# GpSimd makes a quarter of the one-hot tiles in the counting loop of a radix sort

### What is the reference?

```python
edge_index = jnp.stack([src, dst])
x = _layernorm(x + _L0_gnn_ref(x, edge_index, edge_weight, L0_gnn_W_l, L0_gnn_b_l, L0_gnn_W_r), axis=-1)
x = _layernorm(x + _L1_gnn_ref(x, edge_index, edge_type_16, L1_gnn_W1, L1_gnn_root1, L1_gnn_bias1, L1_gnn_W2, L1_gnn_root2, L1_gnn_bias2), axis=-1)
x = _layernorm(x + _L2_gnn_ref(x, edge_index, L2_gnn_W, L2_gnn_b), axis=-1)
x = _layernorm(x + _L3_gnn_ref(x, edge_index, L3_gnn_W1, L3_gnn_b1, L3_gnn_W2, L3_gnn_att_src, L3_gnn_att_dst, L3_gnn_b2), axis=-1)
```

```python
summed = jax.ops.segment_sum(msgs, dst, num_segments=num_nodes)
```

### What was edited?

In the low pass the tiles of the last column of each round (t = 3, one of each list) are no longer made by VectorE but by GpSimd, with the same instruction. GpSimd's loop over the rounds is unrolled. Buffers, semaphores and the matmuls stay as they are.

```diff
                         with dve.Fori(0, ROUNDS) as i:
                             for t, j in ORDER:
+                                if t == TURNS - 1:
+                                    continue
                                 k = j * TURNS + t
                                 dve.wait_ge(hot_used[k].sem, hot_used[k].at(i))
                                 one_hot(i, t, j, count_hot_ready)
...
                 @block.gpsimd
                 def _(pool):
+                    if not digit:
+                        pool.wait_ge(chain.sem, marks["records"])
+                        for i in range(ROUNDS):
+                            for j in range(LISTS):
+                                t = TURNS - 1
+                                k = j * TURNS + t
+                                pool.wait_ge(hot_used[k].sem, hot_used[k].at(i))
+                                pool.tensor_scalar(hot[:, k, :], iota[:, :], dig[:, j, i * TURNS + t:i * TURNS + t + 1], None, ALU.is_equal).then_inc(count_hot_ready[k].sem, 1)
                     with pool.Fori(0, ROUNDS) as i:
                         for t, j in ORDER:
                             k = j * TURNS + t
```

### Where does the old version spend its time?

One profiled execution on the slowest core, in us unless ns is written; L12 is line 12 of the kernel. 1 busy time (PEld: TensorE's weight loads), 2 busy tenths in 40 slices (PEclk: granted clock), 3 DMA queues, 4 the chain that ended last, 5 costly groups with the idle time before them and its releaser, 6 DMA issues. The chain is left out here.

```text
span 6685.8 us, 99821 instructions
## 1 busy us (share of the span) xinstructions
PE 4417.7 (66%) x20833; PEld 3171.4 (47%) x20833; DVE 4422.3 (66%) x12127; ACT 2636.3 (39%) x6493; POOL 4703.4 (70%) x4787
## 2 busy tenths in 40 slices
PE   4777555398998999989989989100008890005998
PEld 2322111277886767767767767100007770004666
DVE  6766555677888875558867766455436666666776
ACT  0333222255664223332235555344433332333555
POOL 0777677376777877778877757677677776776664
PEclk9766555599998999999999999555559995557999
DMA  1000100267996549984589976788778984557998
GB/s 19 2 2 2 12 2 2 64 202 233 308 308 201 144 148 305 313 280 142 144 308 398 393 248 202 258 306 305 216 206 284 309 301 140 155 156 263 368 354 290
DMA packets 559142, 1385.89 MB, mean 207 GB/s; under 512 B 162837, under 2 KB 321234, under 8 KB 559042
## 3 DMA queue, kind: packets, MB, share of 16 engines
q0 software_dynamic: 206240, 498.61, 25.9%
q1 hardware_dynamic: 296066, 578.31, 25.6%
q10 hardware_dynamic: 56736, 308.03, 11.4%
HBM read 913.84 MB, written 470.69 MB: 207 GB/s over the span
## 5 line engine op out<-in xcount | busy, mean ns | idle before, releaser
L1115 POOL DMA_INDIRECT in_n<-seg_d,ends_d x1955 | 1901.3, 973 | 678.8 <-issue 572.8
L1171 ACT COPY xT_n<-ps_n 128x512 f32<-128x512 f32 x975 | 509.1, 594 | 1366.2 <-PE ps_n L1132 1366.2
L1145 PE MATMUL ps_n<-w_g,xT_n 128*128 128x256 f32 x3128 | 767.9, 396 | 50.9 <-DVE u_n L1255 50.2
L1184 ACT ACTIVATE u_n<-u_n,scale_n 128x256 f32<-128x256 f32 x1564 | 796.5, 595 | 1.4 <-ACT u_n L1184 1.4
L1145 PE MATMUL ps_n<-w_root,xT_n 128*128 128x256 f32 x3128 | 758.6, 393 | 48.9 <-DVE u_n L1274 48.9
L1145 PEld LDWEIGHTS ps_n<-w_g,xT_n 128*128 128x128 f32 x3128 | 588.4, 195 | 181.6 <-issue 97.0
L1145 PEld LDWEIGHTS ps_n<-w_root,xT_n 128*128 128x128 f32 x3128 | 582.3, 193 | 175.4 <-issue 93.9
L1274 DVE TENSOR_TENSOR u_n<-ps_n,in_n 128x512 f32<-128x512 f32 x588 | 402.2, 684 | 380.2 <-DMA in_n<-seg_d,ends_d 248.4
L614 POOL DMA_INDIRECT sorted_lo<-outrec_lo,to_lo x400 | 388.7, 972 | 222.0 <-ACT to_lo L550 200.1
L1132 PE MATMUL ps_n<-ident,in_n 128*128 128x128 f32 x3910 | 487.1, 275 | 84.0 <-DVE in_n L1235 44.5
L994 PE MATMUL ps_e<-acc_e,carry_d 128*128 128x260 f32 x8 | 3.3, 503 | 785.6 <-DVE acc_e L914 784.9
(11 more groups left out here) (366 smaller groups left out, 9872.0 us busy)
## 6 DMA issues: line engine op xcount, KB each, us to landing
in_n<-x SPq DMA_DIRECT2D x195, 768.0 KB
in_n<-x SPq DMA_DIRECT2D x130, 780.0 KB
x<-u_n ACTq DMA_DIRECT2D x130, 768.0 KB
y<-u_n ACTq DMA_DIRECT2D x130, 768.0 KB
in_n<-y SPq DMA_DIRECT2D x130, 768.0 KB
seg_d<-acc_e SPq DMA_DIRECT2D x600, 130.0 KB
seg_d<-res_e SPq DMA_DIRECT2D x400, 130.0 KB, 3.0
x<-u_n ACTq DMA_DIRECT2D x65, 780.0 KB
```

What stands on the lines that cost most here:

```text
L1115: pool.indirect_dma_start(out=inp[s][0][0:pp, q, :], out_offset=None, in_=ins[0][0][:, :], in_offset=bass.IndirectOffsetOnAxis(ap=o.ends[0 ...
L1145: last = pe.matmul(out_ps[0:pp, g, q * D:(q + 1) * D], xT[:, s % 2, g, z:z + pp], matrix[:, c, :], start=(bias is None and c == 0), stop=( ...
L1171: last = act.copy(xT[:, s % 2, g, 0:m * D], turn_ps[:, g, 0:m * D])
L1184: last = act.activation(u[s][0:pp, q, 0:D], u[s][0:pp, q, 0:D], ACT.Identity, bias=scale[0:pp, s, q, 1:2], scale=scale[0:pp, s, q, 0:1])
```

### How fast was the old version?

| | before |
|---|---|
| time, median of 3 runs | 6693.01 us (6691.95 to 6695.97) |
| the profiled execution's own time | 6687.54 us |
| span of the profile | 6685.8 us |
| VectorE busy over the span | 4422.3 us (66%) |
| GpSimd busy over the span | 4703.4 us (70%) |
| TensorE matmuls busy over the span | 4417.7 us (66%) |
| counting loop | from 84 to 163 us |
| ranking loop of the low pass | from 168 to 662 us |

### Faster or slower?

Run time stayed within half a per cent, up by 0.35%.

| | before | after |
|---|---|---|
| time, median of 8 runs each | 6692.48 us (6687.49 to 6699.56) | 6713.64 us (6706.64 to 6727.84) |
| ratio to before | | 1.0035, 95% interval 1.0025 to 1.0046 |
| span of the profile | 6685.8 us | 6708.9 us |
| counting loop, first to last matmul start | 84.3 to 162.6 us, 78.3 us | 88.0 to 187.7 us, 99.7 us |
| GpSimd busy over the span | 4703.4 us | 4792.6 us |

The kernel is slower by about 21 us in the medians. The counting loop alone is longer by 99.7 - 78.3 = 21.4 us. The spans differ by 23.1 us: 21.4 in the loop, 3.7 more before the loop starts (where nothing was changed), and 2.0 less behind it (from the last start to the end it is 6523.2 us before and 6521.2 after). So the loss of these two executions lies in the loop.

A forecast was written before the change was run, and what follows sets the result against it. VectorE was taken to bound the counting loop; with GpSimd taking full turns, 58.9 + 47.3 = 106.2 us there, 27.7 us more, gave 6720.7 us. Predicted: 6720 us, range 6675 to 6746.

The forecast's parts named there:

- VectorE sets the pace of the counting loop before: Counting loop before the change: VectorE's 400 tiles fill 78.5 us of 79, 196 ns apart, while TensorE has gaps.
- every microsecond there is one of the end: Counting loop: TensorE needs all counts before the base, and every scatter follows, so its microseconds count in full.
- at best 19.6 us from VectorE: Counting loop: VectorE keeps 300 tiles at 196 ns, 58.9 us, at best 19.6 us less.
- GpSimd's tile at some 470 ns: Counting loop: GpSimd's compare of 256 elements, estimated from memset and select rows at some 470 ns, 47 us in all.
- Alone it would hide behind VectorE's six tiles (1.18 us): Each counting round: GpSimd's 0.95 us would, without interference, fit behind VectorE's six tiles of 1.18 us.
- the two engines take turns fully: Counting loop: VectorE and GpSimd exclude each other, 58.9 + 47.3 = 106.2 us, 27.7 us more, kernel 6720.7 us.
- The rows that were read as a sign of hindrance: VectorE's tile: 282 ns in the counting loop, 301 ns in the loop behind, taken as VectorE and GpSimd interfering.
- The way to the other side: Counting loop: engines overlap, GpSimd's 470 ns hide, 15 to 19 us go: 6675 us; faster by over 0.2% had 0.21.

### Why was the prediction right in its number and wrong in its mechanism?

The main cause of the measured outcome: GpSimd needs 0.90 us for one such tile while VectorE and TensorE stand still, and 1.00 us beside VectorE. With two tiles in each of 50 rounds it became the slowest link, at 2.0 us a round where VectorE alone needed 1.57 for all eight. The counting loop grew from 78.3 to 99.7 us, 21.4 us, and the kernel from 6692.5 to 6713.6 us.

- That VectorE sets the pace of the counting loop before, and that every microsecond there is one of the end: right. VectorE filled 78.5 of 79 us, and the loop's 21.4 us are what the whole kernel lost, within the noise. One row was misread on the way: the 11.1 us that TensorE waits for a tile are one wait ahead of the loop's first matmul. Its waits for tiles within the loop show at the weight load (PEld), about 0.35 us once a round. Waits of the kernel before (waiter, releaser, us in total, times, longest):

```profile
PEld ph_lo L574 <- DVE hot_lo L483: 29.1, 48, 12.0
PE ph_lo L574 <- DVE hot_lo L483: 11.1, 1, 11.1
```

- That the change takes at best 19.6 us from VectorE: right as a bound, but it was never reached. VectorE was busy 81.7 us with 300 tiles, where 58.9 us had been the floor.
- GpSimd's tile at some 470 ns: this step failed. Measured alone it is 0.90 us, nearly twice that. The estimate took the slope of another instruction, a select, and got even that one wrong: it split a select of 128 elements (283 ns) into a fixed part borrowed from memset, 93 ns, and called the rest 1.5 ns an element. With 256 elements the select takes 393 ns, 0.9 ns an element; the compare takes 2.5 ns an element over 0.26 us fixed.
- "Alone it would hide behind VectorE's six tiles (1.18 us)": wrong for that reason. Two tiles are 1.8 us a round even with nothing in their way. When VectorE read its input from PSUM and hindered GpSimd no more, GpSimd's tile fell to 0.90 us and the loop still took 90.2 us.
- That the two engines take turns fully, 300 x 196 ns + 100 x 470 ns = 106.2 us: wrong. With both at work for 60 us, VectorE made 240 tiles while GpSimd made about 60; alone those are 47 and 54 us, together 101, done in 60. Each GpSimd tile cost VectorE about 0.2 us and was itself about 0.1 us longer. The slower loop came from a slow tile and a partial hindrance: by the traces 11.9 us of the 21.4 are the bare price of the tile and 9.5 the hindrance. The two errors, a tile too cheap and an exclusion too strong, cancelled to within 7 us (forecast +27.7, measured about +21). So it was luck that the forecast came this close: its mechanism does not hold.
- The rows that were read as a sign of hindrance (282 ns alone, 301 ns in the loop where GpSimd issues scatters) point the way that was measured for compares. Whether the scatters cause the 301 ns no run tests, and the rows could not say how large a hindrance is.
- The way to the other side (6675 us, GpSimd's tiles hide behind six of VectorE's) fails on the same wrong price.

With one tile of eight on GpSimd, whose 1.07 us does hide, the kernel took 6696.2 us, ratio 1.0003 (0.9994 to 1.0013): no gain that the runs can show. VectorE is spared 196 ns for a tile and loses 0.14 us to the hindrance; the loop was 2.0 us shorter.

The Trainium skill ("SBUF — State Buffer", section "Who interferes with whom") says that of a GpSimd instruction and a VectorE instruction in a mode that takes both ports, the one that comes second is blocked for the whole instruction of the other. The measurement decides otherwise for these two compares: during one GpSimd tile of 1.00 us VectorE finished about four tiles from SBUF, and lost about 0.22 us. Its statement that a VectorE instruction with at most one SBUF input, outside the two-port modes, does not contend with GpSimd fits the trace: with VectorE's input in PSUM, GpSimd's tile went back to its lone 0.90 us. The Trainium skill ("GPSIMD Engine Reference", section 4.1, "Engine selection") advises VectorE for elementwise work on a tile, and the trace agrees; it also calls one-input instructions on GpSimd roughly line-rate, and there the measurement decides otherwise: this compare has one tensor input and a value per partition, and takes GpSimd 0.90 us for 256 elements (2.5 ns for each further one) against 0.196 us on VectorE.

### What carries over to other kernels?

Price a moved instruction by a row of that very instruction, and if there is none, measure it alone in two widths before moving work: the select's 0.9 ns an element is off from the compare's 2.5 by a factor of almost three here. An engine that is idle takes over work for nothing only if its share of each round, at its own price, is shorter than what the others keep; with a tile 0.90 / 0.196 = 4.6 times as dear, a quarter of the tiles is too much before any contention. And then subtract what the helper costs the engine it helps: for each 0.196 us that it takes off, here 0.14 us with one tile of eight and 0.22 us when GpSimd ran without a pause, so even a share that hides brings next to nothing.

### What did the runs show of the hardware that was not expected?

- GpSimd's compare against a value per partition on bf16 takes 0.90 us for 256 elements and 0.58 us for 128, while its select takes 0.35 us for 256: instructions of one engine with the same shapes differ by more than twice.
- VectorE's one-hot tile costs 196 ns from SBUF with GpSimd idle, about 250 ns on average with GpSimd at the same kind of work, and about 260 ns from PSUM, where none of its 300 tiles was held up beside GpSimd (340 to 354 ns each in the records): the hindered fast form is about as slow as the form that is not hindered.
- The hindrance comes in one piece: with both engines at work without a pause, one VectorE tile in four, one for each GpSimd tile, took some 0.41 us to the next instead of about 0.20 us.
